# Normalising and state input on ScalarE, W1 of a unit by DMA, biases on TensorE and GpSimd, and the first half's combine among the second half's units, in a routed feed-forward / attention / feed-forward kernel

**Profiler page.** How to read it: one execution, slowest core, us unless ns; L and a number is a source line. 1 busy time by engine, 2 the same in 40 slices (tenths; PEclk the granted TensorE clock), 3 DMA queues, 4 the chain that set the end, 5 groups by cost and what they waited for, 6 DMA issues and landing times.

```text
span 952.4 us, 12461 instructions
## 1 busy us (share of the span) xinstructions
PE 618.2 (65%) x3563; PEld 524.1 (55%) x3563; DVE 351.8 (37%) x1218; ACT 281.2 (30%) x699; POOL 253.3 (27%) x283
## 2 busy tenths in 40 slices
PE   3633744999828888864753649999853377999000
PEld 2523643999717666652532437778752276998000
DVE  5711500222217664228898212373451011221221
ACT  1202211555414434302221213344310134554000
POOL 2272273000353000143301740000007450000675
PEclk9975875999958788977866759999975588999555
DMA  9711011222312111010000110111101121220222
GB/s 308 264 53 39 12 53 36 56 58 64 85 46 67 40 34 37 25 34 22 23 1 8 50 48 12 45 45 34 35 18 61 41 62 48 74 63 23 74 75 72
DMA packets 68889, 53.42 MB, mean 56 GB/s; under 512 B 8684, under 2 KB 62680, under 8 KB 68824
## 3 DMA queue, kind: packets, MB, share of 16 engines
q1 hardware_dynamic: 59984, 35.21, 12.4%
q0 software_dynamic: 8192, 16.79, 5.9%
q10 hardware_dynamic: 648, 0.62, 0.2%
HBM read 26.77 MB, written 25.82 MB: 55 GB/s over the span
## 4 chain that ended last, share of the span: by engine, by line
PE 47%; DVE 19%; another core or an unknown queue 18%; issue 7%; POOL 5%; DMA 1%; ACT 1%; DVEq 1%; SPq 0%; ACTq 0%; POOLq 0%
PE Y L972 20%; PE HA L958 8%; PE HB L958 7%; POOL G L512 5%; PE Z L1001 2%; DVE x_tok L800 2%; PE Z L1068 2%; DVE XN L710 1%; PE TX L940 1%; DVE nrm L710 1%; PE Z L980 1%; DVE stats L823 1%; PE Z L1056 1%; PE Z L1105 1%
## 5 line engine op out<-in xcount | busy, mean ns | idle before, releaser
L972 PE MATMUL Y<-W,hf 128*128 (+1 forms) x1760 | 250.5, 301 | 51.6 <-issue 23.9
L972 PEld LDWEIGHTS Y<-W,hf 128*128 128x128 f32 x1760 | 238.3, 213 | 78.9 <-issue 74.9
L512 POOL DMA_INDIRECT G<-sorted_y_dram,posI x128 | 121.8, 951 | 383.4 <-DMA sorted_y_dram<-yo 204.1
L498 POOL DMA_INDIRECT sorted_x_dram<-XN,posI x128 | 124.7, 974 | 299.6 <-DVE posI L770 261.9
L551 ACT ACTIVATE hf<-HA,colv 128x256 f32<-128x256 f32 (+1 forms) x248 | 98.2, 447 | 231.9 <-PE HA L958 107.0
L677 DVE TENSOR_TENSOR yo<-Y,b2bc 128x256 f32<-128x256 f32 (+1 forms) x92 | 35.3, 384 | 252.4 <-PE Y L972 185.4
L551 ACT ACTIVATE hf<-HB,colv 128x256 f32<-128x256 f32 (+1 forms) x248 | 98.2, 449 | 44.6 <-remote 34.9
L958 PE MATMUL HA<-xb,w1r 128*128 128x256 f32 (+1 forms) x368 | 89.7, 370 | 26.3 <-issue 19.8
L958 PE MATMUL HB<-xb,w1r 128*128 128x256 f32 (+1 forms) x368 | 87.8, 364 | 17.7 <-ACT hf L551 10.0
L537 ACT ACTIVATE xb<-TX 128x256 f32<-128x256 f32 (+1 forms) x92 | 32.4, 352 | 205.6 <-PE TX L940 147.9
L958 PEld LDWEIGHTS HB<-xb,w1r 128*128 128x128 f32 x368 | 67.4, 204 | 26.0 <-ACT hf L551 10.4
(11 more groups left out here) (159 smaller groups left out, 580.4 us busy)
## 6 DMA issues: line engine op xcount, KB each, us to landing
xin<-sorted_x_dram SPq DMA_DIRECT2D x64, 128.0 KB
sorted_y_dram<-yo SPq DMA_DIRECT2D x64, 128.0 KB
sorted_x_dram<-gel SPq DMA_DIRECT2D x2, 2496.0 KB, 11.8
W<-in_L_ffn_w_dram SPq DMA_DIRECT2D x16, 256.0 KB, 6.0
x_tok<-in_L_attn_x_dram SPq DMA_DIRECT2D x8, 256.0 KB, 6.4
sorted_x_dram<-XN,posI POOLq DMA_INDIRECT x128
G<-sorted_y_dram,posI POOLq DMA_INDIRECT x128
out_dram<-x_tok SPq DMA_DIRECT2D x8, 256.0 KB
```

The lines of the kernel that those rows point to most:

```text
L498: pool.indirect_dma_start(xs_dram[h][:, :], rows_of(k, i), XN[:, i, :], None).then_inc(s_sc[h], 16)
L512: pool.indirect_dma_start(G[:, j % 2, k, s, :], None, ys_dram[h][:, :], rows_of(k, HALF_S * h + SUB * t + s)).then_inc(s_ga[t], 16)
L972: ins = MM(Y[:, s * P:(s + 1) * P], hf[:, u.m % 2, c, s * P:(s + 1) * P], W[:, e, 1, c * P:(c + 1) * P], start=c == 0, stop=c == HC - 1)
```

**Starting point.**

- median of 3 executions: 955.89 us (951.99 to 956.3)
- profiled execution: 954.1 us, span 952.4 us
- TensorE busy (matmul): 618.2 us, 65%
- VectorE (DVE) busy: 351.8 us, 37%
- ScalarE (ACT) busy: 281.2 us, 30%
- GpSimd (POOL) busy: 253.3 us, 27%
- chain that ended last: PE 47%, DVE 19%, another core or an unknown queue 18%, issue 7%, POOL 5%
- granted TensorE clock, mean: 0.81 of full speed

**Computes.**

```python
def ffn(xf):                                  # 4096 tokens x 128
    logits = xf @ gate_w + gate_b
    top_w, top_i = top_k(logits, 2)
    combine = (softmax(top_w)[..., None] * one_hot(top_i, 8)).sum(1)
    for e in range(8):
        out += combine[:, e:e+1] * (gelu(xf @ w1[e] + b1[e]) @ w2[e] + b2[e])
    return out + gelu(xf @ ws1 + bs1) @ ws2 + bs2

def attn(x):                                  # no softmax attention: a linear state recurrence
    h = layernorm(x, ln1_g, ln1_b)
    xc = silu(depthwise_conv3(h @ w1.T + b))
    s = ssm(xc, A, Bm, Cm)                    # h_t = A h_(t-1) + Bm xc_t, output Cm h_t
    x = (s * silu(h @ v1.T + b)) @ w2.T + b + x
    h = layernorm(x, ln2_g, ln2_b)
    return gelu(h @ ff1.T + b) @ ff2.T + b + x

x = x + 0.5 * ffn(layernorm(x))
x = x + attn(layernorm(x))
x = x + 0.5 * ffn(layernorm(x))
```

**Change tried.** Normalising moves from VectorE to ScalarE, as `x * rst + nmr` with `nmr = -mean * rst`. In the mixing stage a tile is normalised once, into XN, where before it was once for the matmuls and once for the residual; the residual is XN times a `ratio` of each token. The bias `w2_b` is added by a matmul of a row of ones, `ff2_b` by GpSimd ahead of time. The copy of the state input (UE) moves to ScalarE. W1 of a routed unit comes into one of three `w1r` buffers by a DMA from SyncE. The second biases are loaded from the SyncE queue and not ahead of TensorE's first instruction. G has three buffers. Two shared units more stand behind the last routed units, the pause in the list is 20 slots and not 26, the combine and the store of the first half's tiles stand among the second half's routed units, and some mixing steps are a slot earlier.

```diff
     parts = [("S", 0, 0, 0, 8), ("S", 0, 1, 0, 4), ("R", 0, 0, 0, UNITS), ("R", 0, 1, 0, UNITS), ("S", 0, 1, 4, 8),
-             ("S", 1, 0, 0, 8), ("R", 1, 0, 0, UNITS), ("S", 1, 1, 0, 4), ("R", 1, 1, 0, UNITS), ("S", 1, 1, 4, 8)]
+             ("S", 1, 0, 0, 8), ("R", 1, 0, 0, UNITS), ("S", 1, 1, 0, 2), ("R", 1, 1, 0, UNITS), ("S", 1, 1, 2, 8)]
     units, r = [], 0
...
 ROUTED = [u for u in UNIT if u.routed]
-PAUSE_AT, PAUSE = 62, 26
+PAUSE_AT, PAUSE = 62, 20
...
             put(s + 1, "ST", 1, k)
-            put(s + 2, "CH", 1, k)
-            put(s + 3, "NR", k)
+            put(s + 1, "CH", 1, k)
+            put(s + 2, "NR", k)
             put(s + 4, "T", k)
-            put(s + 4, "NY", k)
-            put(s + 5, "HT", k)
+            put(s + 4, "HT", k)
             put(s + 6, "WV", k)
-            put(s + 7, "X1", k)
-            put(s + 8, "CV", k)
-            put(s + 8, "VZ", k)
-            put(s + 9, "TH", k)
-            put(s + 9, "VV", k)
-            put(s + 10, "XC", k)
+            put(s + 6, "X1", k)
+            put(s + 7, "VZ", k)
+            put(s + 7, "CV", k)
+            put(s + 8, "TH", k)
+            put(s + 8, "VV", k)
+            put(s + 9, "XC", k)
             put(s + 11, "BM", k)
-            put(s + 12, "UE", k)
-            put(s + 12, "RB", k)
+            put(s + 11, "UE", k)
...
     prepare(1, 1, 188)
+    for t, s in enumerate([238, 243, 248, 253]):
+        put(s, "CB", 1, t)
+        put(s + 2, "OUT", t)
     return aux
...
             steps.append(("DN", tick[s - 3].m))
+    for k in range(HALF_T, 2 * HALF_T):
+        steps += [("CB", 1, k), ("OUT", k)]
     return steps
...
 PLAN = plan()
+MOMENTS = {step[1:]: n + 1 for n, step in enumerate(p for p in PLAN if p[0] == "CH")}
...
         xfT = sb("xfT", [P, NS * P])
-        G = sb("G", [P, 2, 2, SUB, D])
-        w1r = sb("w1r", [P, 2, HID])
+        G = sb("G", [P, 3, 2, SUB, D])
+        w1r = sb("w1r", [P, 3, HID])
         hf = sb("hf", [P, 2, HC, 2 * P])
...
         yo = sb("yo", [P, 3, 2, D])
-        nrm = sb("nrm", [P, 2, SUB, D])
         nrm2 = sb("nrm2", [P, 2, SUB, D])
...
                 (cw[:], conv_w.rearrange("d a k -> d (a k)")),
-                (bw2[:], w2_b.rearrange("(a d) -> a d", a=1).to_broadcast([P, D])),
+                (bw2[:], w2_b.rearrange("(a b d) -> a b d", a=1, b=1).to_broadcast([1, SUB, D])),
                 (bf2[:], ff2_b.rearrange("(a d) -> a d", a=1).to_broadcast([P, D]))]
...
             zero(0)
+            for dst, src in b2_loads:
+                sp.dma_start(dst, src).then_inc(s_b2, 16)
             for n in range(1, NE):
...
-            given = 0
+            def w1_in(u):
+                if first_routed(u):
+                    sp.wait_ge(s_eid, 2 * u.f + u.h + 1)
+                if u.r == 0:
+                    sp.wait_ge(s_wex, 16 * 2 * E)
+                e = sp.value_load(eid[0:1, 2 * u.f + u.h, u.q:u.q + 1], min_val=0, max_val=E)
+                if u.r >= 3:
+                    sp.wait_ge(s_up, 2 * ROUTED[u.r - 3].m + 2)
+                sp.dma_start(w1r[:, u.r % 3], W[:, e, 0]).then_inc(s_w1[u.r % 3], 16)
+
+            given = taken = 0
             for name, *key in PLAN:
...
                     m = key[0]
+                    while taken < len(ROUTED) and ROUTED[taken].m <= m + 2:
+                        w1_in(ROUTED[taken])
+                        taken += 1
                     while given < len(ROUTED) and ROUTED[given].m <= m + 3:
...
                     rows_out(UNIT[key[0]])
-            for k in range(NB):
-                sp.wait_ge(s_cb, NB + k + 1)
-                sp.dma_start(out_view[:, SUB * k:SUB * (k + 1), :], x_tok[:, SUB * k:SUB * (k + 1), :]
-                             ).then_inc(s_out, 16)
+                elif name == "OUT":
+                    k = key[0]
+                    sp.wait_ge(s_cb, NB + k + 1)
+                    sp.dma_start(out_view[:, SUB * k:SUB * (k + 1), :], x_tok[:, SUB * k:SUB * (k + 1), :]
+                                 ).then_inc(s_out, 16)
             sp.wait_ge(s_out, 16 * NB)
...
                         pool.wait_ge(s_wTc, 3)
-                    since(pool, s_cb, j - 1)
+                    since(pool, s_cb, j - 2)
                     for s in range(SUB):
                         for k in range(2):
-                            pool.indirect_dma_start(G[:, j % 2, k, s, :], None, ys_dram[h][:, :],
+                            pool.indirect_dma_start(G[:, j % 3, k, s, :], None, ys_dram[h][:, :],
                                                     rows_of(k, HALF_S * h + SUB * t + s)).then_inc(s_ga[t], 16)
+
+            def add_bias(h):
+                for k in range(HALF_T * h, HALF_T * (h + 1)):
+                    pool.wait_ge(s_nr, k + 1)
+                    xs = x_tok[:, SUB * k:SUB * (k + 1), :]
+                    nc.gpsimd.tensor_tensor(xs, xs, bf2[:].unsqueeze(1).to_broadcast([P, SUB, D]), ALU.add
+                                            ).then_inc(s_pb, 1)
...
             gather(0, 0)
+            pool.wait_ge(s_ld2, 16 * len(late))
+            add_bias(0)
             gather(0, 1)
             scatter(1, 0)
+            add_bias(1)
             scatter(1, 1)
...
         def _(act):
-            for dst, src in early + b2_loads:
+            for dst, src in early:
                 act.dma_start(dst, src).then_inc(s_ld, 16)
...
+            def normalise(dst, src, k, which, done):
+                for s in range(SUB):
+                    i = SUB * k + s
+                    ins = nc.scalar.activation(dst(s), src[:, i, :], ACT.Identity, scale=rst[:, which, i:i + 1],
+                                               bias=nmr[:, which, i:i + 1])
+                ins.then_inc(done, 1)
+
             for name, *key in PLAN:
...
                                          ).then_inc(free("PT", f, k, 0), 1)
+                elif name == "NM":
+                    f, k = key
+                    act.wait_ge(s_mom, MOMENTS[3 * f, k // HALF_T])
+                    normalise(lambda s: XN[:, SUB * k + s, :], x_tok, k, 0, s_nm)
+                elif name == "NR":
+                    k = key[0]
+                    act.wait_ge(s_mom, MOMENTS[1, k])
+                    act.wait_ge(s_sc[k // HALF_T], 16 * 2 * HALF_S)
+                    normalise(lambda s: XN[:, SUB * k + s, :], x_tok, k, 1, s_nr)
+                elif name == "NR2":
+                    k = key[0]
+                    act.wait_ge(s_mom, MOMENTS[2, k // HALF_T])
+                    if k >= 2:
+                        filled(act, "T2", k - 2, 0)
+                    normalise(lambda s: nrm2[:, k % 2, s, :], XN, k, 0, s_nr2)
+                elif name == "UE":
+                    k = key[0]
+                    t = k % HALF_T
+                    filled(act, "BM", k, 0)
+                    if k >= HALF_T:
+                        filled(act, "CMM", HALF_T - 1, 0)
+                    hs = slice((t % 2) * NST, (t % 2 + 1) * NST)
+                    nc.scalar.activation(Vt[hs, t // 2, :], bank("BM", k, 0)[hs, :], ACT.Copy
+                                         ).then_inc(free("BM", k, 0), 1)
                 elif name == "TW":
...
-            def copy_w1(u):
-                if first_routed(u):
-                    dve.wait_ge(s_eid, 2 * u.f + u.h + 1)
-                if u.r == 0:
-                    dve.wait_ge(s_wex, 16 * 2 * E)
-                e = dve.value_load(eid[0:1, 2 * u.f + u.h, u.q:u.q + 1], min_val=0, max_val=E)
-                since(dve, s_up, 2 * (u.m - 2) + 2 if u.r >= 2 else 0)
-                nc.vector.tensor_copy(w1r[:, u.r % 2], W[:, e, 0]).then_inc(s_w1, 1)
-
             def evacuate(u):
...
                 if u.routed:
+                    if first_routed(u):
+                        dve.wait_ge(s_eid, 2 * u.f + u.h + 1)
                     e = dve.value_load(eid[0:1, 2 * u.f + u.h, u.q:u.q + 1], min_val=0, max_val=E)
...
                 count(TS(mean[:, r], lnt[:, 0, r], 0.5, None, ALU.mult))
-                count(TT(lnt[:, 3, r], lnt[:, 1, r], lnt[:, 1, r], ALU.mult))
-                link(TS(lnt[:, 4, r], lnt[:, 2, r], 1.0 / D, None, ALU.mult))
-                link(STT(lnt[:, 0, r], lnt[:, 3, r], 0.25, lnt[:, 4, r], ALU.mult, ALU.add))
+                link(STT(lnt[:, 3, r], lnt[:, 1, r], 0.25, lnt[:, 1, r], ALU.mult, ALU.mult))
+                link(STT(lnt[:, 4, r], lnt[:, 2, r], 1.0 / D, lnt[:, 3, r], ALU.mult, ALU.add))
                 if both:
-                    count(TS(ve[:, 1, r], lnt[:, 0, r], 1.0 + EPS, EPS * EPS, ALU.mult, ALU.add))
-                link(TS(ve[:, 0, r], lnt[:, 0, r], EPS, None, ALU.add))
+                    count(TS(ve[:, 1, r], lnt[:, 4, r], 1.0 + EPS, EPS * EPS, ALU.mult, ALU.add))
+                link(TS(ve[:, 0, r], lnt[:, 4, r], EPS, None, ALU.add))
                 v, y0, sq, vy = ve[:, 0:n, r], ny[:, 0, 0:n, r], ny[:, 1, 0:n, r], ny[:, 2, 0:n, r]
...
```

(91 more changed lines are left out.)

**After the run.** The kernel now needs 2.7% more time.

The changed kernel takes 981.47 us (median of 10 runs) against 956.5 us, a ratio of 1.0266 with a 95% interval of 1.0239 to 1.0292: slower by 2.7%. Its profiled execution has a span of 976.7 us, the one of before 952.4 us.

What follows compares the result with a forecast made beforehand. It took the end, where TensorE idles 70 us behind gathers held by order, as what the change acts on most, with VectorE near its limit in mixing. Sum: 956 - 30 - 20 + 13 - 18 - 3 + 3 = 901 us, range 866 to 930.

Steps and rivals of the forecast that it cites:

- 30 + 20 - 13 = 37 us: Second FFN's order: 30 us off the end, 20 off holes before the second half's routed units, 13 back for disturbed units.
- ScalarE has room.: Mixing stage: ScalarE can take work moved off VectorE, which is near its limit; 18 us taken for the relief.
- 18 us for relieving VectorE: Mixing stage: half the normalising, W1 copies, biases and a state copy leave VectorE, busy 45.7 of 65 us; gains 18.
- 20 of this: Holes of 12.6, 11.3 and 5.7 us before second half's routed units: fewer shared units and later gathers save 20 us.
- 10 to 15 back: Second half's routed units: the first half's gathers now beside them disturb them, costing 10 to 15 us.
- 20 gained, 13 back: Around the second half's routed units: 20 us gained from the holes, 13 us lost to gathers disturbing units.
- 30 less: From the last routed store to the end: about 86 us becomes 56, since only 32 gathers can follow.
- The third buffer: End of kernel: a third G buffer lets three tiles of gathers stand beside six shared units; within the 30 us.
- The start, "3": Start of kernel: an earlier start, without the second biases, gives 3 us.
- 3 in waits: Routed units: W1 transfers, 256 KB a unit, cost perhaps 3 us in waits.
- The strongest way to slower: 92 routed units each wait 1.5 us for W1 behind SyncE's queue: 1039 us at worst, 970 with half; slower 0.05.

**Why the prediction was wrong.**

It forecast 901 us, by way of gathers taken off the end and work taken off VectorE; the kernel took 981.5, a ratio of 1.027 to the kernel before. The slowdown has two main causes of much the same size, and putting either back takes about half of it away or more. One is the normalising on ScalarE: with it alone back on VectorE (once for each tile in the mixing stage, as in the changed kernel) the ratio fell to 1.011. The other is the new order: with the old order back the ratio fell to 1.014, and with only a gather held back one tile more, as before, to 1.012. The three intervals overlap, so which of the two is larger is not shown. With both put back, the normalising and the whole order, the kernel ran at 0.991 of the time before: the other moves gain a little.

In the terms of the sum, the order was to give 30 + 20 - 13 = 37 us and cost some 12, and the moves with the earlier start were to give 18 and cost some 13. So the steps on the order were further off, by 49 us, than those on the moves, by 31.

**"ScalarE has room."** This step failed. The prediction read ScalarE's share of busy time, 30%, and VectorE's high share in the mixing stage, and took 18 us for relieving VectorE. But 128 x 128 elements take 488 ns on ScalarE against 343 to 366 on VectorE, and they stand there between the gelus, behind statistics that VectorE still makes. What counts is when TensorE gets the tile. From the third to the seventeenth routed unit of the second FFN's first half, with the old order, TensorE waited 7.8 us for tiles normalised on ScalarE against 0.6 for those of VectorE, and the stretch took 110 us against 95; with the new order it waited 6.3 against 2.1 and the stretch took 96.9 against 89.8. In the changed kernel with only the normalising put back, the first routed unit came 8 us earlier (165.7 against 174.1 us). The second FFN's first routed unit, behind the mixing stage, came 9 us earlier, so within the mixing stage it made no difference which engine normalised, and the first routed unit of the second FFN's second half 21 us earlier. The relief of VectorE in the mixing stage is real, but it comes from the other moves: from the third routed unit of the second half to the second FFN's first shared unit 247.2 us became 230.5 in the changed kernel and 231.1 with the old order and the normalising on VectorE. So of the 18 us some 16 came true there; what the normalising cost elsewhere and what the order cost were more.

**"20 of this": two shared units fewer, and the gathers later.** In the chain of work that ended last the kernel before has holes, stretches that no engine's work explains, before the second half's routed units of the second FFN, all beside indirect transfers of GpSimd. The prediction took them as something that a later place of the gathers would shorten. The first of the holes belonged to a scatter, and the routed units cannot start without its rows. With the shorter pause in the list this scatter started at 748.6 us and not at 712.2, and two shared units fewer stood in front of the units that need it: TensorE waited 33.8 us for the rows, and 23.9 us for those of the first half, where in the kernel before it waited for neither. Even without the gathers beside the routed units the first of them was emptied at 806.5 us, against 797.9 before. With the old order back both waits were gone; the shorter pause and the two shared units were not put back one by one. How much of the 58 us of waiting is a net loss is not shown, since the kernel before went slowly through the same scatters.

**Gathers beside the units, "10 to 15 back".** This term was put at about half of what it cost. While GpSimd issues indirect transfers without a pause, the units go on for some four to nine microseconds and then nearly stop until the run ends (called a halt here). With the 32 gathers beside the second half's routed units left out, and so without part of its work, the changed kernel took 945.9 us, its first routed unit of the second half came 25 us earlier and the last 29 us earlier. Together with the wait for scattered rows, "20 gained, 13 back" became a first routed unit 34 us later.

**The end, "30 less".** The mechanism was right and the size was not: from the last routed unit to the end 84.1 us became 65.2, 19 less. The 24 gathers beside the six shared units halted them too; the last unit was emptied at 955.6 us, and only then could the last tile's combine chain go on and its eight gathers start, at 958.8.

**The third buffer.** The prediction counted it as a help at the end only. It also let the gathers of the first FFN run on: 32 without a pause where there had been 24, and the unit after them came at 302.0 and not 284.6 us; with one tile less ahead it came at 290.6.

**The start, "3", and the W1 transfers, "3 in waits".** With the old order and VectorE normalising, without the second biases ahead of TensorE, the first shared unit was emptied at 40.0 us and not 44.3; ScalarE's normalising took this back (45.3). The W1 term was as small as forecast: copied by VectorE instead, in the old order, the kernel took 1.013 of the time before, against 1.014. The strongest way to slower that the prediction named, waits for W1, was not what happened.

**The halts are not what tells the two kernels apart on the whole.** With a wait after every fourth indirect transfer the changed kernel took 868.4 us and the kernel before 852.7, so the change still costs 2.2%. How that 2.2% divides was not taken apart by a run. The traces show one part: with the shorter pause in the list, the second FFN's routing stands three shared units later, its first scatter starts 25 us later (449.5 against 424.5 us), and TensorE waits 82.3 us for scattered rows before the first routed units of its two halves, against 45.2.

**What to carry to other kernels.**

Look in the timeline at what the other engines do while GpSimd issues indirect transfers: here a pause of 1.5 us after every fourth was worth 11% to either kernel, more than all that the change meant to win. Before independent work is taken away from in front of a consumer, or a list is shortened, look up when the consumer's data is complete: here the shorter list moved a scatter behind the work that had covered it. Before work is moved to an engine with a low busy share, ask who waits for its result, what stands before it in that engine's order, and how long one piece takes there. More buffers also mean longer runs, so a buffer that lets a disturbing engine run on can cost more than it hides.

**What the runs showed of the hardware.**

A run of indirect transfers issued by GpSimd every 1.25 us, 0.3 us apart, delays what VectorE and ScalarE wait for from TensorE: gelus start 17.6 and 23.3 us after the recorded end of the matmuls they read, while TensorE reacts to both within 0.2 us. It sets in some four to nine microseconds into a run (ScalarE stands from 44.4 us on in the run that starts at 40.7, from 922.7 on in the one that starts at 914.0) and ends within some 5 us of its end. A pause of 1.5 us after every fourth transfer takes it away in the first scatter, and 11% of either kernel's time with it (981.5 to 868.4 us, and 956.1 to 852.7 us). A limit of four under way without a pause does nothing (981.7 us) and never holds GpSimd up, and the last transfer of a run of 48 lands 2.25 us after its start, so transfers do not pile up. Which path inside the chip the signals share with GpSimd's issuing was not shown, nor whether the length of the pause or the number between pauses matters more, nor whether it is the missing issue or the empty queue that helps. The Trainium skill, page "SBUF — State Buffer", section "Who interferes with whom", has contention between engines only on the port pair that VectorE and GpSimd share. ScalarE, whose gelu reads PSUM, was halted here as well, so that rule does not describe these halts.
